# Local attention over 16 taps: groups skewed against each other, four tanh buffers, a scoring vector among 127 zeros

## What was changed

The loops over groups are written out. TensorE, VectorE and ScalarE interleave the four runs of taps of group g with the softmax and the output of group g - 1 and with the turn and the projection of group g + 1. There are four tanh buffers, two of the projections and of the tap scores, and three of the normalised rows; each PSUM product has a bank of its own. ScalarE takes over the normalisation and the copies out of PSUM, for which GpSimd also makes the negative mean times the reciprocal deviation. The scoring vector has 127 zeros on each side, and a tap's matmul has 128 columns of weights and writes 128 rows instead of 16. Some semaphores get other names.

```diff
-    return [... ("v_among_zeros", np.pad(w["L3_attn_v"], ((0, 0), (TAPS - 1, TAPS - 1))))]
+    return [... ("v_among_zeros", np.pad(w["L3_attn_v"], ((0, 0), (127, 127))))]
...
-        bank = [st.ps(f"bank{i}", [128, 512]) for i in range(6)]
-        x = Turned(st, "x", bank[0])
-        proj = st.sb("proj_padded", [128, U, PADDED])
-        qT = st.sb("qT", [128, U, T])
-        th = [st.sb(f"tanh{b}", [128, TAP_RUNS, U, T]) for b in range(2)]
+        bank = [st.ps(f"bank{i}", [128, 512]) for i in range(8)]
+        x_ps, proj_ps, q_ps, tap_ps, row_ps, band_ps, out_ps = bank[0], bank[1], bank[2], bank[3:5], bank[5], bank[6], bank[7]
+        rows = [st.sb(f"x_rows{b}", [T, U, C]) for b in range(3)]
+        cols = st.sb("x_cols", [128, TOK])
+        proj = [st.sb(f"proj_padded{b}", [128, U, PADDED]) for b in range(2)]
+        qT = [st.sb(f"qT{b}", [128, U, T]) for b in range(2)]
+        th = [st.sb(f"tanh{b}", [128, TAP_RUNS, U, T]) for b in range(RUNS)]
...
         @block.vector
...
+            def tap_sums(g, r):
+                if r == 0:
+                    dve.wait_ge(proj_ready.sem, proj_ready.at(g))
+                if g >= 1:
+                    dve.wait_ge(scored.sem, scored.at(g - 1, r))
...
+            for g in range(GROUPS + 1):
+                more = g < GROUPS
+                if more:
+                    tap_sums(g, 0)
+                if g >= 2:
+                    add_output(g - 2)
+                if more:
+                    tap_sums(g, 1)
+                if g >= 1:
+                    shift(g - 1)
+                if more:
+                    tap_sums(g, 2)
+                if g >= 1:
+                    divide(g - 1)
+                if more:
+                    tap_sums(g, 3)
+                if g + 2 < GROUPS:
+                    statistics(g + 2)
+            add_output(GROUPS - 1)
 
         @block.tensor
...
-                        at = TAPS - 1 - k
-                        last = nc.tensor.matmul(bank[3][0:TAPS, 0:TOK], w("v_among_zeros")[:, at:at + TAPS], th[r % 2][:, i, :, :].rearrange("p u t -> p (u t)"),
-                                                start=(k == 0), stop=(k == TAPS - 1))
+            def score_taps(g, r):
+                if r == 0 and g >= 2:
+                    pe.wait_ge(score_copied.sem, score_copied.at(g - 2))
+                pe.wait_ge(tanh_done.sem, tanh_done.at(g, r))
+                for i in range(TAP_RUNS):
+
+                    k = r * TAP_RUNS + i
+                    last = nc.tensor.matmul(tap_ps[g % 2][:, 0:TOK], w("v_among_zeros")[:, 127 - k:255 - k], th[r][:, i, :, :].rearrange("p u t -> p (u t)"),
+                                            start=(k == 0), stop=(k == TAPS - 1))
+                last.then_inc(scored.sem, 1)
...
+            turn_x(0)
+            project(0)
+            for g in range(GROUPS + 1):
+                more, ahead = g < GROUPS, g + 1 < GROUPS
+                if more:
+                    score_taps(g, 0)
+                if g >= 1:
+                    turn_scores(g - 1)
+                if more:
+                    score_taps(g, 1)
+                if ahead:
+                    turn_x(g + 1)
+                if more:
+                    score_taps(g, 2)
+                if ahead:
+                    project(g + 1)
+                if more:
+                    score_taps(g, 3)
+                if g >= 1:
+                    turn_band(g - 1)
+                    attend(g - 1)
 
         @block.scalar
...
+            def normalise(g):
+                if g >= 3:
+                    act.wait_ge(out_made.sem, out_made.at(g - 3))
+                act.wait_ge(norm.rstd_ready.sem, norm.rstd_ready.at(g))
+                for u in range(U):
+                    last = nc.scalar.activation(rows[g % 3][:, u, :], member(X, g, u), ACT.Identity, scale=norm.rstd[:, u:u + 1], bias=offset[:, u:u + 1])
+                last.then_inc(xn_ready.sem, 1)
...
+            normalise(0)
+            copy_cols(0)
+            normalise(1)
+            copy_projections(0)
+            for g in range(GROUPS + 1):
+                more, ahead = g < GROUPS, g + 1 < GROUPS
+                if more:
+                    tanh(g, 0)
+                if g >= 1:
+                    copy_scores(g - 1)
+                if more:
+                    tanh(g, 1)
+                if ahead:
+                    copy_cols(g + 1)
+                if more:
+                    tanh(g, 2)
+                if g >= 1:
+                    exponentials(g - 1)
+                if more:
+                    tanh(g, 3)
+                if ahead:
+                    copy_projections(g + 1)
+                if g >= 1:
+                    copy_band(g - 1)
+                if g + 2 < GROUPS:
+                    normalise(g + 2)
```

More of the change, by code:

```diff
@@ L1422, in cross1_stage @@
         cols_loaded = [sem(f"ctx_cols_loaded_{n}", 8) for n in ("even", "odd")]
-        xn_ready, x_turned, xT_ready, q_made, q_ready = (sem(n) for n in ("xn_ready", "x_turned", "xT_ready", "q_made", "q_ready"))
+        xn_ready, x_turned, xT_ready, q_made, q_ready = (sem(n) for n in ("xn_ready", "xT_made", "xT_ready", "q_made", "q_ready"))
         keys_made, keys_ready, scores_made, max_ready, exp_done = sem("keys_made", 3), sem("keys_ready"), sem("scores_made"), sem("max_ready"), sem("exp_done")
@@ L3030, in linear_stage @@
         sig = st.semaphore
-        rows_ready, base_ready, x_turned, xT_ready = (sig(n) for n in ("rows_ready", "base_ready", "x_turned", "xT_ready"))
+        rows_ready, base_ready, x_turned, xT_ready = (sig(n) for n in ("rows_ready", "base_ready", "xT_made", "xT_ready"))
         qkv_made, q_ready, low_ready, exp_done, phi_ready = (sig(n) for n in ("qkv_made", "q_ready", "low_ready", "phi_exp_done", "phi_ready"))
@@ L3035, in linear_stage @@
         o_turned, oT_ready, out_made, out_read, y_ready = (sig(n) for n in ("o_turned", "oT_ready", "out_made", "out_read", "y_ready"))
-        stored_x = sig("group_added")
+        stored_x = sig("x_added")
         block = st.block()
@@ L3739 @@
 TAP_RUNS = 4
+TAPS = 16
+PAD_LEFT = (TAPS - 1) // 2
+PAD_RIGHT = TAPS - 1 - PAD_LEFT
+PADDED = T + TAPS - 1
+TAP_RUNS = 4
 def pack_local(w):
-    return [("w1", w["L3_attn_w1"]), ("w2", w["L3_attn_w2"]), ("v_among_zeros", np.pad(w["L3_attn_v"], ((0, 0), (TAPS - 1, TAPS - 1))))]
+    return [("w1", w["L3_attn_w1"]), ("w2", w["L3_attn_w2"]), ("v_among_zeros", np.pad(w["L3_attn_v"], ((0, 0), (127, 127))))]
 def local_stage(core, name, packed):
     nc, X = core.nc, core.X
+    RUNS = TAPS // TAP_RUNS
     with Stage(core, name, GROUPS) as st:
@@ L3754, in local_stage @@
         norm = Norm(st)
-        bank = [st.ps(f"bank{i}", [128, 512]) for i in range(6)]
-        x = Turned(st, "x", bank[0])
-        proj = st.sb("proj_padded", [128, U, PADDED])
-        qT = st.sb("qT", [128, U, T])
-        th = [st.sb(f"tanh{b}", [128, TAP_RUNS, U, T]) for b in range(2)]
+        minus_one = st.sb("minus_one", [T, U])
+        minus_mean, offset = st.sb("minus_mean", [T, U]), st.sb("minus_mean_rstd", [T, U])
+        bank = [st.ps(f"bank{i}", [128, 512]) for i in range(8)]
[5 more added lines that the diff above has]
+        th = [st.sb(f"tanh{b}", [128, TAP_RUNS, U, T]) for b in range(RUNS)]
         score = st.sb("score", [T, U, TAPS])
@@ L3769, in local_stage, with by_member @@
         zeros_ready, zeros_stored = sig("zeros_ready", 1, False), sig("zeros_stored", 16, False)
-        score_copied, score_turned = sig("score_copied"), sig("score_turned")
+        xn_ready, xT_made, cols_ready, proj_made, proj_ready = (sig(n) for n in ("xn_ready", "xT_made", "x_cols_ready", "proj_made", "proj_ready"))
+        sum_ready, tanh_done, scored = sig("tap_sum_ready", RUNS), sig("tanh_done", RUNS), sig("taps_scored", RUNS)
+        score_copied, score_turned, weights_ready, exp_done = (sig(n) for n in ("score_copied", "score_turned", "scores_shifted", "exp_done"))
+        band_ready, band_turned, band_copied, out_made, x_added = (sig(n) for n in ("band_ready", "band_turned", "band_copied", "out_made", "x_added"))
         band_stored, band_loaded = sig("band_stored", 16), sig("band_loaded", 16)
[L3772 to L3775, removed]
         block = st.block()
+        def by_member(a):
+            return a.rearrange("p (u n) -> p u n", u=U)
         @block.sync
@@ L3783, in _ @@
             sp.wait_ge(zeros_stored.sem, zeros_stored.at(0, 15))
-            with sp.Fori(0, GROUPS) as g:
+            for g in range(GROUPS):
                 sp.wait_ge(band_ready.sem, band_ready.at(g))
+                if g >= 1:
+                    sp.wait_ge(band_loaded.sem, band_loaded.at(g - 1, 15))
                 sp.dma_start(band_diagonal, score[:, :, :]).then_inc(band_stored.sem, 16)
                 sp.wait_ge(band_stored.sem, band_stored.at(g, 15))
+                if g >= 1:
+                    sp.wait_ge(band_turned.sem, band_turned.at(g - 1))
```

(105 more changed lines are left out.)

## The computation

```python
x = x + _L3_attn_ref(_layernorm(x, axis=-1), L3_attn_w1, L3_attn_w2, L3_attn_v)
...
def _L3_attn_ref(inputs, w1, w2, v):
    KERNEL_SIZE = 16
...
    x_pad = jnp.pad(inputs, ((0, 0), (pl, pr), (0, 0)))
    idx = jnp.arange(T)[:, None] + jnp.arange(K)[None, :]
    proj = x_pad @ w2
    local_proj = proj[:, idx]
    q = inputs @ w1
    score = jnp.squeeze(jnp.tanh(local_proj + q[:, :, None, :]) @ v, -1)
    weight = jax.nn.softmax(score, axis=-1)
    local = x_pad[:, idx]
    output = jnp.einsum('btk,btkh->bth', weight, local)
    return output
```

## The kernel as it stood

| | |
|---|---|
| median of 3 runs | 5066.66 us (5064.14 to 5090.13) |
| profiled execution | 5072.28 us, span 5070.5 us |
| busy over the span | PE 4081.5, DVE 2850.2, ACT 1777.1, POOL 1078.9 us |
| one stretch of 40 us in the stage (3525 to 3565 us): busy | PE 21.07, PEld 8.02, DVE 15.19, ACT 7.68, POOL 1.01 us |
| the same stretch: granted TensorE clock | 0.70 of full speed |

### One profiled run, no edit

The page is one execution under the profiler, slowest core; times in us unless marked ns, Lnnn a source line. Parts: engine busy times, 40 slices in busy tenths (PEclk is TensorE's granted clock), DMA queues, the critical chain, the costliest instruction groups (busy, mean ns, idle before and its releaser), DMA issues. The chain is left out here.

```text
span 5070.5 us, 73544 instructions
## 1 busy us (share of the span) xinstructions
PE 4081.5 (80%) x24668; PEld 2129.9 (42%) x24668; DVE 2850.2 (56%) x6941; ACT 1777.1 (35%) x2676; POOL 1078.9 (21%) x997
## 2 busy tenths in 40 slices
PE   5677799999976579999788877863577799999962
PEld 2344344444445434444334555441244344444431
DVE  5655665666645556666454443346355665666646
ACT  2254344444431135555422201221153344444420
POOL 5845222222100121111022000000045222122100
PEclk9888899999987769999955876875688799999985
DMA  1000000000000200000000000210000000000000
GB/s 39 1 6 10 14 10 6 6 9 6 3 23 0 20 17 11 11 11 11 20 1 3 0 2 21 53 28 13 9 2 10 14 10 6 6 9 6 3 7 6
DMA packets 112807, 56.24 MB, mean 11 GB/s; under 512 B 102686, under 2 KB 108126, under 8 KB 111582
## 3 DMA queue, kind: packets, MB, share of 16 engines
q1 hardware_dynamic: 112606, 53.59, 4.5%
HBM read 51.06 MB, written 1.98 MB: 10 GB/s over the span
## 5 line engine op out<-in xcount | busy, mean ns | idle before, releaser
L1910 DVE TENSOR_REDUCE L_cross_score_max_parts<-L_cross_scores 128x1 f32<-128x512 f32 (+1 forms) x1344 | 814.4, 651 | 533.1 <-PE L_cross_scores L2056 524.7
L2169 ACT ACTIVATE L_cross_expsT<-L_cross_scoresT 128x800 f32<-128x800 f32 x768 | 608.0, 835 | 719.5 <-PE L_cross_scoresT L2071 719.5
L2071 PE MATMUL L_cross_scoresT<-L_cross_q,L_cross_keys 64*128 64x400 f32 x3072 | 617.2, 511 | 22.0 <-DMA L_cross_q<-L_cross_max_by_tile 22.0
L2080 PE MATMUL L_cross_attended<-L_cross_expsT,L_cross_z 128*64 128x400 f32 x3072 | 605.1, 515 | 0.0
L2426 DVE TENSOR_REDUCE L_cross_score_max_parts<-L_cross_scores 128x1 f32<-128x512 f32 (+1 forms) x672 | 410.1, 652 | 208.1 <-PE L_cross_scores L2528 202.1
L2661 ACT ACTIVATE L_cross_expsT<-L_cross_scoresT 128x800 f32<-128x800 f32 x352 | 275.5, 835 | 280.9 <-PE L_cross_scoresT L2543 280.9
L2056 PE MATMUL L_cross_scores<-L_cross_keys_half,L_cross_q_half 64*128 64x512 f16 (+1 forms) x1344 | 339.4, 379 | 29.9 <-DVE L_cross_score_max_parts L1910 22.7
L2071 PEld LDWEIGHTS L_cross_scoresT<-L_cross_q,L_cross_keys 64*128 64x128 f32 x3072 | 285.4, 190 | 162.6 <-issue 48.7
L2080 PEld LDWEIGHTS L_cross_attended<-L_cross_expsT,L_cross_z 128*64 128x64 f32 x3072 | 187.3, 136 | 227.6 <-issue 186.7
L2056 PEld LDWEIGHTS L_cross_scores<-L_cross_keys_half,L_cross_q_half 64*128 64x128 f16 x1344 | 92.1, 93 | 437.9 <-DVE L_cross_score_max_parts L1910 303.0
L174 POOL TENSOR_TENSOR L_cross_x_norm_rstd<-L_cross_x_norm_var_eps,_cross_x_norm_minus_half 100x1 f32<-100x1 f32 x48 | 26.8, 558 | 903.5 <-DVE L_cross_x_norm_var_eps L147 903.5
(11 more groups left out here) (649 smaller groups left out, 7106.1 us busy)
## 6 DMA issues: line engine op xcount, KB each, us to landing
L_cross_ctx<-ctx_rows SPq DMA_DIRECT2D x48, 352.0 KB
L_cross_ctxT<-ctx_cols SPq DMA_DIRECT2D x32, 361.0 KB, 4.0
weights<-L_self_weights_in SPq DMA_DIRECT2D x2, 1218.0 KB, 6.0
weights<-L_experts_weights_in SPq DMA_DIRECT2D x1, 2306.5 KB, 8.8
weights<-L_cross_weights_in SPq DMA_DIRECT2D x2, 1153.0 KB, 5.1
weights<-L_experts_weights_in SPq DMA_DIRECT2D x1, 2199.0 KB, 8.9
weights<-L_rwkv_weights_in SPq DMA_DIRECT2D x1, 1700.5 KB, 14.2
weights<-L_mlp_weights_in SPq DMA_DIRECT2D x2, 643.5 KB, 4.0
```

The lines of the kernel that those rows point to most:

```text
L1910: nc.vector.tensor_reduce(top3[:, at, k:k + 1], s_ps[s][:, 0:width], AX.X, ALU.max).then_inc(s_read.sem, 1)
L2071: last = nc.tensor.matmul(t_ps[n % 2][:, s, 0:GROUP], keys[i][on, c * 128:(c + 1) * 128], q[i][on, f * GROUP:(f + 1) * GROUP], start=True, ...
L2080: last = nc.tensor.matmul(o_ps[64 * s:64 * s + 64, 0:GROUP], z[i][:, c, 0, :], p[n % 4][:, s, :], start=(c == 0), stop=(c == STEPS_UNIT - 1))
L2169: nc.scalar.activation(p[n % 4][:, :, :], t_ps[n % 2][:, :, 0:GROUP], ACT.Exp, scale=scale).then_inc(exp_done.sem, 1)
```

## On the chip

Change in run time: -1.0%.

The changed kernel takes 5017.48 us in the median of four runs (5014.16 to 5021.4) beside 5067.1 us before, a ratio of 0.9895 with a 95% interval of 0.9872 to 0.9918: 49.6 us less. The profiled execution has a span of 5017.6 us beside 5070.5 us.

What follows compares the result with a forecast made beforehand. The prediction took TensorE, the longest engine of a group, to bound the skewed local attention stage. Head 15 + first group 17 + 3 x 20 + tail 13 made 105 us, 54 us less: 5013 us, range 4997 to 5036.

Steps and rivals of the forecast that it cites:

- one serial chain: Local attention stage, 159 us: engines wait for each other; in a group of about 40 us TensorE is busy only 21.
- Head 15, groups 17 + 3 x 20, tail 13: Forecast length of the changed local attention stage: 105 us, 54 us less than before.
- the sum: Local attention stage added up from one head, four groups and one tail: 105 us, giving 5013 us for the program.
- the higher clock level: TensorE in local attention: expected once idle stretches go; 0.34 us a tap record, about 16 us a group.
- some 3 us of waits a group: Local attention queues: band through DRAM and norm held behind an output lengthen a group from about 16 to 19 us.
- a wait of 22 us: VectorE in local attention: sums waited 22 us for the scores; four tanh buffers were to end this.
- hide behind the stream of 400 columns: Tap matmuls in local attention: the scoring vector's 128 wide columns should be hidden; no separate time was given.
- The other side: Local attention: TensorE at lower clock, 29 us groups, 12 us tails exposed; stage 180 us, program 5088; chance unstated.

## Review

### Why the prediction was right, and where a step of it missed

The cause of the 49.6 us is the skew, the order in which the engines' instructions stand. With the groups put back in order and every other part of the change kept, the stage took 158.5 us, beside 158.9 before the change and 109.1 after it, and the program 0.9989 of the kernel before (0.9974 to 1.0004). With two tanh buffers or with the narrow scoring vector the skewed stage kept its length to 2 us. Whether the skew needs ScalarE's norm and copies for its gain no run shows.

The forecast was 5013 us, from a stage that would shrink by 54 us; it shrank by 49.8 us and the program took 5017.5 us. Point by point:

- *Inside the stage nothing bounds but one serial chain, and three of four heads and tails vanish under the taps of a neighbour.* Right. Head and tail, 13.3 and 12.1 us in the trace before, stand once after the change with 14.1 and 12.7 us. TensorE's wait for the band's way through DRAM fell from 25.4 us in four waits to 6.4 us in one, and that for the normalised rows from 20.5 to 7.2 us.
- *Head 15, groups 17 + 3 x 20, tail 13, together 105 us.* Measured: 14.1, then 20.9, 24.8, 20.5 and 16.0, then 12.7, together 109.1 us. The groups were sized 5 us too short, 77 us against 82.3; head and tail came out 1.2 us below the forecast. That the sum came so near is in part luck: the first three groups missed by 3.9, 4.8 and 0.5 us, and the last, which has no turn and no projection of a next group beside it and was sized like the others, took 4.0 us less.
- *TensorE keeps the higher clock level once its idle stretches go, and so a group of it takes 16 us.* This step failed in three of the four groups: their granted clock was 0.81, 0.86 and 0.92, and only the last was at 1.00. In them TensorE still stood idle for 2 to 3 us ahead of some runs of taps, and several of these runs went in part at the lower level: a run of eight records took 4.57 us after an idle of 2.02 us, and the next one 2.85 us at the higher level. That the idle time brought the lower level is read from this order; no run changed the one without the other. TensorE was busy for 17.0, 19.0, 17.3 and 12.9 us in the four groups where 16 us had been forecast for each.
- *The queues add some 3 us of waits a group, by the band and by the norm behind an output.* The size was a little low and the place right only in part. TensorE idled 3.1 to 5.9 us a group, 16.1 us in all. (16 and 3 us make 19; the sum had gone by 20 for a group without saying why.) The norm behind an output was there once: the tanh that begins the third group stood behind the copy of a band and behind the norm, and TensorE waited 3.26 us. But the wait that came back in three groups was another, for tanh: ScalarE's queue has the copy of the next group's turned rows ahead of the third tanh, and TensorE turns those rows only after the second run of taps. In the first group the sums were all ready by 3538.85 us, and ScalarE, with 6.43 us of idle time, began the third tanh at 3543.35 us. The Trainium skill says the same of the queues ("PSUM — Partial Sum Buffer", section "Engine vs sequencer instructions"): those of ScalarE, VectorE and GpSimd are strict FIFO. The trace agrees, with those 6.43 us. TensorE's three waits of 2.02 us make 6.1 of the 19.1 us that it still waited for tanh over the stage (before, 23.2 us). No run moved that copy, so what another order is worth stays open.
- *Four tanh buffers free the sums from a wait of 22 us.* The wait went, and it was worth next to nothing: with two buffers in the skewed kernel the stage took 111.1 us, 2.0 us more, and the program 0.9892 of the kernel before, beside 0.9895 with four. With the skew VectorE waits for the projections instead, 20.6 us, until the next group may begin. The sum had not counted the 22 us as a gain.
- *The 128 columns of the scoring vector hide behind the stream of 400 columns.* Right, to 1 us: with 16 columns in the skewed kernel the stage took 108.2 us, 0.9 us less. The mean weight load grew from 106 to 220 ns meanwhile. The Trainium skill ("TensorE: Matmul & The Clock Gate", section "Step-by-step: what each phase is for") says that a load's time goes with its columns and that the next load can run under the matmul before it. The trace agrees with the second, as 14.6 us more of loads (27.0 us beside 12.4) made the stage only 0.9 us longer; of the first it shows the direction alone, as eight times the columns took 2.1 times as long.
- *The other side, serial groups at the lower clock for 180 us,* did not happen. Even with the groups in order and the wide vector the stage took 158.5 us. (Its terms, four groups of 29 us with a tail of 12 us and one head of 15 us, make 164 and 179 us; 166 and 180 had been written.)

The range of 4997 to 5036 us held the time. The clock was the weaker part of the argument: over the stage TensorE's idle time fell by 40.4 us (74.5 to 34.1) and its busy time by 9.4 us (84.4 to 75.0), so four fifths of the gain is idle time that was filled.

### What to carry to other kernels

Where no engine is busy for much more than half of a stage, price a skew by the head and the tail of one group times the number of groups less one, and subtract what the middle grows when other work is put into it: here 76 us of heads and tails (three times 25.4), less 25 us of longer groups (82.3 instead of 57.4 us) and 1.5 us of a longer head and tail. More buffers, wider weights and work moved to another engine did nothing without the skew (0.4 us of the stage). After a skew, look in each in-order queue for an instruction that waits for a later product ahead of one whose input is ready: here that was 2.02 us of TensorE's time in each of three groups, read from the trace and not tried in another order.

### What the runs showed that had not been expected

- A matmul with 128 columns of weights instead of 16 did not change the granted clock: 0.81 and 0.83 in the skewed stage, 0.69 and 0.68 in the unskewed one (wide first).
- The same idle time did not always bring the lower level. After 2.02 us of idle the third run of taps took 4.57 us in the first group, 4.65 us in the second and 2.95 us in the third; the last two in the timeline after:

```profile
3566.25 4.65 PE L3909 MATMUL L_local_bank<-L_local_tanh,weights 128*128 128x400 f32 x8 [2.02 <-ACT L_local_tanh L3986]
...
3590.99 2.95 PE L3909 MATMUL L_local_bank<-L_local_tanh,weights 128*128 128x400 f32 x8 [2.02 <-ACT L_local_tanh L3986]
```

- Written-out loops loaded ScalarE's table once in the stage (1.28 us, ahead of the first exponential); the hardware loop had loaded it four times, once ahead of the loop and once after the exponential of each of the first three groups. The three after an exponential lay off the path, under the band's way through DRAM.
